# One register load for two tiles' experts, a new order of the front with second banks, two tables of places, and 12 row slots

### What does this kernel compute?

```python
x = L0_attn_x                                    # (2, 2048, 256)
# _L0_attn_ref: a scan of 2048 steps, then C, D and a layer norm
state = jnp.tanh(state @ A.T + xb_t)             # state (2, 128)
out = jnp.einsum('bsn,dn->bsd', states, C) + D * x
attn = layernorm(out + x) * gamma + beta
x = _layernorm(x + attn, axis=-1)
# _L0_ffn_ref: 8 routed experts in 2 groups of 4, the best group, the top 2 in it, and one shared expert
scores = jax.nn.sigmoid(x @ router_weight.T)
topk_idx = jax.lax.top_k(masked, 2)[1]
y = jnp.einsum('tei,eih->teh', _silu(x @ w_gate) * (x @ w_up), w_down)     # I = 128
routed = jnp.einsum('teh,te->th', y, comb)
shared = _silu(x @ sw_gate) * (x @ sw_up) @ sw_down
x = _layernorm(x + routed + shared, axis=-1)
```

### What was edited?

It does five things. (1) TensorE loads the four expert numbers of two tiles with one load, in the first of the two expert blocks of every second tile. (2) In a period of the front, the first half's output of the shared expert is added (`Z`) ahead of the second half's inner product, the projection of the next group comes before the choice, and the norm is split into `b` and `B`. (3) From group 3 on, the second half of the shared expert and of the transposes has a bank of its own. (4) The table of places is made twice: one for 16 tiles when the groups up to the last but one are placed, one for 27 behind the last. The number of tiles stays 43. (5) All tiles use a ring of 12 row slots in memory that the last group's columns do not touch, where 14 slots over all of it served before, and their loads no longer wait for the last group.

```diff
-    CHECKS = ((G - 1, L + 11),)
+    CHECKS = ((G - 2, 16), (G - 1, 27))
...
-                atoms += [[("W", n), ("H", n + 1)], [("D", g), ("w", g)], [("W", n + 1)]]
+            places = [("E", o)] + [("V", o, t) for t in range(T4)]
+            turn = [[("Y", g, half), ("T", g, half), ("K", g, half)] for half in range(2)]
+            up = [[("U", n), ("s", n)], [("L", g), ("Q", g)], [("U", n + 1), ("s", n + 1)]]
+            if p < G:
+                atoms = [[("M", p), ("r", p)], [("P", o)], *turn, places, [("S", p)], *up, [("b", p)], [("H", n)], [("W", n)],
+                         [("B", p), ("R", p)], [("Z", n)], [("H", n + 1)], [("W", n + 1)]]
                 if p + 1 < G:
                     atoms.append([("A", p + 1)])
-                atoms += [[("X", p, 0), ("X", p, 1)], [("Z", n)], [("Z", n + 1)]]
+                atoms += [[("D", g), ("w", g)], [("X", p, 0), ("X", p, 1)], [("Z", n + 1)]]
+            else:
+                atoms = [[("P", o)], *turn, places, *up, [("N", 0)], [("H", n), ("W", n)], [("H", n + 1)], [("Z", n), ("W", n + 1)],
+                         [("D", g), ("P", g)], [("Z", n + 1)], [("w", g), ("E", g)] + [("V", g, t) for t in range(T4)], [("N", 1)]]
...
-    NEAR, WIDE = 6, 14
+    RING = 12
...
-        x2_turn = ps_x2[:, :].bitcast(F16).rearrange("p (a k t) -> p a k t", a=2, k=KT)
-        ps_gu = bank[6]
+        def x2_turn(g, half):
+            return (bank[1] if half and g >= 3 else ps_x2)[:, :].bitcast(F16).rearrange("p (a k t) -> p a k t", a=2, k=KT)
+        def ps_gu(n):
+            return bank[0] if n % 2 and n >= 7 else bank[6]
...
-                    if j == BEFORE_LAST:
-                        sp.wait_ge(up_done, 2 * G)
-                        sp.wait_ge(logits_done, G)
+                    if j == 0:
+                        sp.wait_ge(up_done, 2 * (G - 1))
+                        sp.wait_ge(logits_done, G - 1)
...
-                    pe.wait_ge(x2_kept, 2 * g + half)
+                    pe.wait_ge(x2_kept, 2 * g + half if g < 3 else 2 * g + half - 1)
...
             def up(n):
                 if n:
-                    pe.wait_ge(h_done, n)
+                    pe.wait_ge(h_done, n if n < 7 else n - 1)
...
             def know(j):
-                pair[j].append(pe.value_load(tabE[0:1, len(pair[j]), j:j + 1], min_val=0, max_val=E - 1))
+                n = min(2, starts[check_of[j] + 1] - j)
+                _, values = nc.values_load_multi_w_load_instructions(tabE[0:1, j:j + n, :].rearrange("p j r -> p (j r)"),
+                                                                     engines=(mybir.EngineType.PE,), min_val=0, max_val=E - 1)
+                for i in range(n):
+                    pair[j + i] = values[2 * i:2 * i + 2]
             def up_tile(j):
                 if j == starts[check_of[j]]:
                     pe.wait_ge(table_ready, check_of[j] + 1)
                     know(j)
-                    know(j)
-                if j == BEFORE_LAST:
+                if j == 0:
                     pe.wait_ge(scaled1, T4 * G)
                     pe.wait_ge(h_done, 2 * G)
                     pe.wait_ge(zbase_done, 2 * G)
+                    pe.wait_ge(slots_ready, G)
...
-                            if m == 3 and j + 1 < starts[check_of[j] + 1]:
+                            if r == 0 and m == 3 and (j - starts[check_of[j]]) % 2 and j + 1 < starts[check_of[j] + 1]:
                                 know(j + 1)
```

More of the change, by code:

```diff
@@ L59, in ssm_moe_kernel @@
     NS_ = 2 * G
-    BEFORE_LAST = starts[-2]
     ENDS = []
@@ L75, in put, with iterations @@
             seq.extend(tokens)
-        def iterations(c):
-            j0, j1 = starts[c], starts[c + 1]
-            for i in range(j0, j1 + 8):
+        def iterations():
+            for i in range(NT + 8):
                 def of(name, lag):
-                    return [(name, i - lag)] if j0 <= i - lag < j1 else []
+                    return [(name, i - lag)] if 0 <= i - lag < NT else []
                 out = of("gp", 1) + of("u", 1) + of("us", 1) + of("uh", 1) + of("v", 2) + of("ve", 2) + of("t", 0) + of("te", 0)
@@ L85, in iterations @@
                 z, y = i - 3, i - 4
-                if j0 <= z < j1 and ENDS[end_of[z]][-1] == z:
+                if 0 <= z < NT and ENDS[end_of[z]][-1] == z:
                     out.append(("rr", end_of[z]))
-                if j0 <= y < j1 and ENDS[end_of[y]][-1] == y:
+                if 0 <= y < NT and ENDS[end_of[y]][-1] == y:
                     out += [("o", j) for j in ENDS[end_of[y]]] + [("os", j) for j in ENDS[end_of[y]]]
[L90 to L95, removed]
+                yield out
         steps = [("scan", i) for i in range(L)]
@@ L104, in plan @@
         scan(4)
-        put(("A", 0), ("M", 0), ("r", 0), ("S", 0), ("B", 0), ("R", 0))
+        put(("A", 0), ("M", 0), ("r", 0), ("S", 0), ("b", 0), ("B", 0), ("R", 0))
         scan(4)
@@ L112, in plan @@
         scan(1)
-        put(("T", 0, 1), ("K", 0, 1), ("B", 1), ("R", 1))
+        put(("T", 0, 1), ("K", 0, 1), ("b", 1), ("B", 1), ("R", 1))
         for atom in ([("U", 0), ("s", 0)], [("L", 0), ("Q", 0), ("H", 0)], [("U", 1), ("s", 1), ("D", 0), ("w", 0), ("H", 1)],
@@ L151, in plan @@
         assert not steps
[L152 to L155, removed]
+        put(*[("ld", j) for j in range(NT)])
+        for it in iterations():
+            put(*it)
         return seq
@@ L160, in tile_bank @@
     def tile_bank(j):
-        return j % 2 if j >= BEFORE_LAST else 0
-    def same_bank_before(j):
-        return next((i for i in range(j - 1, -1, -1) if tile_bank(i) == tile_bank(j)), None)
-    NEAR, WIDE = 6, 14
+        return j % 2
+    RING = 12
     def slot_of(j):
-        return j % NEAR if j < BEFORE_LAST else NEAR + (j - BEFORE_LAST) % WIDE
+        return j % RING
     def use_of(j):
-        return sum(1 for i in range(j) if slot_of(i) == slot_of(j))
-    slots_used = sorted(set(slot_of(j) for j in range(NT)))
+        return j // RING
     with ExitStack() as ctx:
@@ L239, in ssm_moe_kernel @@
         y1 = w32[:, 0:2 * T4 * DM].rearrange("p (a t d) -> p a t d", a=2, t=T4)
-        near = sb("near", [P, 2, W])
         def trow(j):
[L244 to L249, removed]
+            half, s = slot_of(j) // (RING // 2), slot_of(j) % (RING // 2)
+            assert (RING // 2) * W <= (G - 1) * GT
+            return xT[:, half, :, :].rearrange("p l c -> p (l c)")[:, s * W:(s + 1) * W]
         x2T = xT[:, :, :, :].rearrange("p k l c -> p k (l c)")
@@ L304, in ssm_moe_kernel @@
         lookup = sb("lookup", [P, NT, 2, E], F16)
-        tabE = sb("tabE", [P, 2, NT], I32)
+        tabE = sb("tabE", [P, NT, 2], I32)
         tabR = sb("tabR", [P, NT], I32)
@@ L363, in ssm_moe_kernel @@
             sem("up_done"), sem("silu_done"), sem("h_done"), sem("down_done"), sem("zbase_done"))
-        row_in = {s: sem(f"row_in{s}") for s in slots_used}
-        out_sent = {s: sem(f"out_sent{s}") for s in slots_used}
+        row_in = [sem(f"row_in{s}") for s in range(RING)]
+        out_sent = [sem(f"out_sent{s}") for s in range(RING)]
         tx_turned, tx_kept, tup_done, tsilu_done, th_ready, th_turned, th_kept, ty_done = (
@@ L394, in ssm_moe_kernel @@
         CHOICE_STEPS, SLOT_STEPS, WEIGH_STEPS = 13, 3, 5
-        sl_a, sl_b, sl_t = near[:, 0, 0:DM], near[:, 0, DM:2 * DM], near[:, 1, 0:DM]
-        sl_s = near[:, 1, DM:DM + P]
+        sl_ab = tsg[:, :, :, :].rearrange("p a r i -> p (a r i)")
+        sl_a, sl_b = sl_ab[:, 0:DM], sl_ab[:, DM:2 * DM]
+        sl_t = th_[:, 0, :, :].rearrange("p r i -> p (r i)")
+        sl_s = thT[:, 0, 0, :]
         SL_PE, SL_ACT, SL_DVE, SL_POOL = 4 + 2 * E1, 3 + E1, 41 + 2 * E1, 9
@@ L461, in _ @@
                     load_tile(token[1])
-            for s in slots_used:
+            for s in range(RING):
                 sp.wait_ge(out_sent[s], 16 * sum(1 for j in range(NT) if slot_of(j) == s))
@@ L563, in turn_x2 @@
                         for k in range(KT):
-                            last = pe.transpose(x2_turn[:, a, k, t * P:(t + 1) * P],
+                            last = pe.transpose(x2_turn(g, half)[:, a, k, t * P:(t + 1) * P],
                                                 rows16[:, g * T4 + 2 * half + t, a, k * P:(k + 1) * P], ident16[:, :])
@@ L604, in up @@
                         for pw, px in ((0, 0), (0, 1), (1, 0)):
-                            last = pe.matmul(ps_gu[:, i * 2 * P:(i + 1) * 2 * P], w16[:, pw, E, k, i, :], cols[:, px, k, :],
+                            last = pe.matmul(ps_gu(n)[:, i * 2 * P:(i + 1) * 2 * P], w16[:, pw, E, k, i, :], cols[:, px, k, :],
                                              start=(m == 0), stop=(m == 3 * KT - 1))
@@ L621, in turn_tile @@
                 pe.wait_ge(row_in[slot_of(j)], 16 * (use_of(j) + 1))
-                before = same_bank_before(j)
-                if before is not None:
-                    pe.wait_ge(tx_kept, before + 1)
+                if j >= 2:
```

(36 more changed lines are left out.)

### Where does the old version spend its time?

One profiled execution on the slowest core, in us unless ns is written; L12 is line 12 of the kernel. 1 busy time (PEld: TensorE's weight loads), 2 busy tenths in 40 slices (PEclk: granted clock), 3 DMA queues, 4 the chain that ended last, 5 costly groups with the idle time before them and its releaser, 6 DMA issues.

```text
span 425.7 us, 7668 instructions
## 1 busy us (share of the span) xinstructions
PE 302.2 (71%) x2237; PEld 231.5 (54%) x2237; DVE 234.7 (55%) x928; ACT 152.6 (36%) x354; POOL 138.7 (33%) x237
## 2 busy tenths in 40 slices
PE   6999979857476746765470578778788788778760
PEld 5989979746364635564350345555555555455440
DVE  4659764575857484748559144454454454454450
ACT  2554164440514142323420124444444444444440
POOL 3020121421515060606123003434434434444462
PEclk9999999997886697669565699999999999999995
DMA  7998000110202020202022742233223223320000
GB/s 211 310 291 315 2 0 2 52 51 0 103 0 103 0 102 0 102 2 102 0 103 104 225 127 75 80 92 103 92 94 101 87 93 103 94 63 24 18 29 2
DMA packets 21002, 36.80 MB, mean 86 GB/s; under 512 B 3029, under 2 KB 9694, under 8 KB 20961
## 3 DMA queue, kind: packets, MB, share of 16 engines
q1 hardware_dynamic: 16336, 23.50, 18.7%
q0 software_dynamic: 4624, 12.79, 8.1%
HBM read 20.00 MB, written 17.71 MB: 89 GB/s over the span
## 4 chain that ended last, share of the span: by engine, by line
PE 59%; DVE 14%; issue 11%; ACT 5%; SPq 4%; DMA 3%; POOL 2%; POOLq 1%; DVEq 0%
PE bank L657 19%; PE bank L678 9%; PE bank L605 5%; PE bank L549 4%; PE bank L552 4%; PE bank L511 4%; PE bank L617 4%; PE bank L516 3%; PE bank L564 2%; SPq L415 2%; PE bank L628 2%; ACT xT L798 2%; PE bank L669 2%; DVE w L1002 2%; DVE rows L1176 1%
## 5 line engine op out<-in xcount | busy, mean ns | idle before, releaser
L657 PE MATMUL bank<-w,xTt 128*128 x516 | 79.2, 278 | 36.6 <-issue 31.7
L657 PEld LDWEIGHTS bank<-w,xTt 128*128 128x128 f16 x516 | 38.8, 98 | 81.4 <-issue 76.3
L1195 DVE SCALAR_TENSOR_TENSOR th_<-bank,tw,tsg 128x128 f32<-128x128 f32 x86 | 26.2, 347 | 78.7 <-ACT tsg L822 78.7
L1371 POOL TENSOR_TENSOR rstd<-mv,eps 128x2 f32<-128x2 f32 (+2 forms) x38 | 9.5, 250 | 168.7 <-DVE mv L988 88.7
L1404 POOL DMA_INDIRECT out_dram<-xT,where x43 | 43.9, 1021 | 56.6 <-ACT xT L834 49.9
L822 ACT ACTIVATE tsg<-bank,g_un 128x256 f32<-128x256 f32 x43 | 20.4, 473 | 100.7 <-PE bank L657 100.7
L617 PE MATMUL bank<-wd,h 128*128 128x256 f32 x64 | 24.3, 518 | 32.5 <-DVE rows L1176 32.5
L678 PE MATMUL bank<-wd,thT 128*128 x172 | 46.8, 394 | 0.2 <-ACT thT L828 0.2
L1390 POOL DMA_INDIRECT xs_dram<-rows,slot_i x32 | 33.0, 1030 | 30.0 <-DVE slot_i L1083 13.2
L511 PE MATMUL bank<-xT,BT 128*128 128x128 f32 x256 | 40.1, 280 | 0.0
L798 ACT ACTIVATE xT<-bank 128x1024 f16<-128x1024 f16 x16 | 16.4, 1022 | 58.2 <-PE bank L564 58.2
(11 more groups left out here) (180 smaller groups left out, 529.7 us busy)
## 6 DMA issues: line engine op xcount, KB each, us to landing
xT<-xs_dram SPq DMA_DIRECT2D x43, 262.0 KB, 2.7
rows<-in_L_attn_x_dram SPq DMA_DIRECT2D x7, 512.0 KB, 5.7
xs_dram<-cmp SPq DMA_DIRECT2D x1, 3144.0 KB, 14.7
wd<-in_L_ffn_w_down_dram SPq DMA_DIRECT2D x1, 1024.0 KB, 8.9
out_dram<-xT,where POOLq DMA_INDIRECT x43, 2.5
rows<-in_L_attn_x_dram SPq DMA_DIRECT2D x2, 256.0 KB, 3.2
xs_dram<-rows,slot_i POOLq DMA_INDIRECT x32, 3.0
xs_dram<-cmp SPq DMA_DIRECT2D x1, 262.0 KB, 15.6
```

Of the source, the lines that this page charges most:

```text
L657: last = pe.matmul(ps_tu(j)[:, r, :, :].rearrange("p w i -> p (w i)"), xTt[:, j % 2, 2 * px + k, :], w16[:, pw, bass.ds(e, 1), k, :, :].re ...
L1195: stt(th_[:, j % 2, r, :], ps_tu(j)[:, r, 1, :], tw[:, j % 4, r:r + 1], tsg[:, j % 2, r, :], ALU.mult, ALU.mult).then_inc(th_ready, 1)
```

### How fast was the old version?

| | before |
|---|---|
| median of 3 runs | 430.69 us |
| profiled execution, its own time | 427.52 us |
| its span | 425.7 us |
| TensorE matmul busy | 302.2 us (71%) |
| VectorE busy | 234.7 us (55%) |
| ScalarE busy | 152.6 us (36%) |
| GpSimd busy | 138.7 us (33%) |
| mean granted TensorE clock | 0.891 |

### What was expected?

TensorE was taken to bound the tiles, a serial chain over TensorE, ScalarE and VectorE the front. From 430.7 us, 19 (loads), 18 (front) and 8 (boundary) came off: 385.7, predicted as 386 us, range 375 to 401.

### Did it help?

Faster: a run takes 13.8% less time than it did.

The changed kernel takes 371.09 us (median of 10 runs, 368.37 to 374.24), the kernel before 430.08 us in the same comparison: the ratio is 0.8616, with a 95% interval of 0.859 to 0.8642. The profiled execution took 370.15 us with a span of 368.4 us; busy are TensorE 280.6 us, VectorE 238.0, ScalarE 153.7 and GpSimd 138.7, and the mean granted clock is 0.933 (0.891 before). Each profile is of a single execution, and that of the kernel before, 427.52 us, is shorter than any of its ten runs (429.72 to 430.99 us). Lengths of stretches taken from two profiles are therefore good to about 2 us.

The account below looks back on a forecast made before the run.

Parts of the forecast that it names:

- The front: Front's serial chain, 21 us a period: addition comes ahead, choice runs beside next projection; 3 us a period, 18 us in all.
- the loads: Tiles' register loads: 84 stalls of 0.38 us become about 20; 14 to 24 us go of 31.7, taken as 19.
- the boundary: Between last group and tiles: first 16 tiles' rows are there early, two tiles' matmuls run beside the second table; 8 us.
- the floor: VectorE's own work in a front period, 13 of every 20 us, taken as the limit to shortening it.
- My strongest way to the other side: Four-value load stalls in proportion, tiles win nothing; first table on last group's chain, front only moves waits: 433 us; slower 0.02.
- Twelve slots instead of 14: Row slots of the tiles: fewer should cost nothing, since a tile's load lands in 2.7 us.
- The second banks: In the front, they take off part of waits of 7.7 and 2.9 us, within the front's 18 us.

### Why was the prediction wrong, point by point?

The time was forecast at 386 us (375 to 401) and is 371.1 against 430.1 before. The direction and the stretches were right; the size of the largest term was not. The front gave 18.1 us more than forecast, the loads 4.3 less and the boundary 0.1 more.

**The main cause of the outcome is one place in VectorE's order.** In the kernel before, VectorE added the first half's shared output only behind the choice of experts, and the second down projection, and with it the next projection, stood waiting for that addition, 31.1 us in six periods. With only this addition moved ahead in the kernel before, it took 404.3 us instead of 430.6; with only this addition put back behind the choice in the changed kernel, it took 397.3 instead of 371.1. Both ways it is worth 26 us. The other parts, each put back alone in the changed kernel, cost 15.3 us (expert numbers loaded one by one), 9.2 (one table behind the last group) and 7.9 (no second banks). With the 26.2 us that makes 58.6 of the 59.0: each difference is good to 1 or 2 us, and within that no overlap shows. The addition and the banks share the front; the others act in stretches of their own. The projection's place ahead of the choice in the list did nothing by itself, since TensorE issues only the one and VectorE only the other.

**The front was put at 18 us and gave 36.1** (from 128.5 to 92.4 us between the second and the last group's first up projection). This is the step that failed: I took 3 us a period, and 6.0 came, 4.1 of idle time and 1.9 of faster matmuls. It failed at two places:

- I set the gain of that wait (5.2 us in each of six periods) against a new one, of the second inner product, which now stands behind the addition, and named VectorE's 13 of every 20 us as the floor. The new wait is real but small, 7.3 us in six periods, 1.2 us each. The floor was well read but far off: a period of 21.4 us may lose 8 before it comes to 13. It is near now. VectorE is busy for 13.3 of each 15.4 us, in the last two periods for 13.2 of 14.2 and 13.1 of 14.0, and the largest wait of TensorE left in the front is one for VectorE, 12.1 us in six periods (8.8 before).
- I summed idle time alone and left TensorE's clock out, although the page showed it at 5 to 9 tenths in just that stretch. The same 616 matmuls took 78.9 us of the front before and take 67.6 now, 11.3 us less, at a granted clock of 0.88 instead of 0.78. Of the 36.1 us, 24.8 are idle time and 11.3 are faster matmuls. The last number varies: in two more kernels with the same front (loads one by one, one table) the idle time is the same within 0.1 us, and the matmuls are 10.0 and 8.9 us faster than before. That the clock counts by itself shows in a kernel before whose waits were filled with matmuls that nobody reads: more work, no wait removed, the front's clock at 0.82, its own matmuls busy for 3.6 us less, and 1.2% less time (interval 0.6 to 1.8%). The two levels are 1.2 and 2.4 GHz. In the kernel before, the down projection takes 1.03 us ahead of a wait of 5.81 us and 2.04 us behind it, and the pairs of projection matmuls after it 1.06 us first and 0.60 us later (timeline of TensorE):

```profile
154.72 1.03 PE L617 MATMUL bank<-wd,h 128*128 128x256 f32 x4
161.56 2.04 PE L617 MATMUL bank<-wd,h 128*128 128x256 f32 x4 [5.81 <-DVE rows L1176]
163.40 1.06 PE L549 MATMUL bank<-CT,states 128*128 128x256 f32 x2
...
166.19 0.60 PE L549 MATMUL bank<-CT,states 128*128 128x256 f32 x2
```

The granted clock in the same trace is 1.00 up to 158.0 us, 0.50 from 161.5 to 165.1 and 1.00 again from 166.2: it fell while TensorE stood idle and rose after it had worked. The Trainium skill, "TensorE: Matmul & The Clock Gate", Part 1, says the same in general: the array's clock is halved by default, and activity releases it. The trace agrees: four matmuls of the same form take 2.04 us behind that wait and 1.03 us ahead of it.

**The loads were put at 19 us and gave 14.7** (the stretch from the third tile's matmuls to the end, 180.1 to 165.4 us, and again 180.1 with the loads one by one). The stall was mis-sized: I expected 0.4 to 0.9 us for a load of four values, and it is 1.3 us against 0.38 for one, so that only 5.2 of the 31.7 us of stalls went. My strongest way to the other side, a stall in proportion to the values with nothing won, came close in its first half: over three times the stall for four times the values. Each value still needs its own 148 ns of register arithmetic and 18 ns of bounds check in the queue, and only the load itself (333 ns for four, 301 for one) is shared. Its second half did not follow, because of a term that I had not seen: a block of 12 matmuls takes 1.48 us in one piece and 1.83 in three. With 20 breaks where there were 84 the expert matmuls are busy for 69.8 us instead of 79.2, and these 9.4 us and the 5.2 of stalls are 14.6 together. The Trainium skill, "TensorE: Matmul & The Clock Gate", "Step-by-step: what each phase is for", says that in a stream one matmul's drain overlaps the next one's fill. The trace agrees in that each of these matmuls is recorded as 0.273 us long while in a piece one starts every 0.11 us; what the extra 0.17 us of a break consists of it doesn't show, since the profile models the ends of matmuls.

**The boundary was put at 8 us and gave 8.1** (33.1 to 25.0 us from the last group's first up projection to the third tile's matmuls). With one table of 43 tiles behind the last group it is 33.3 us again, with a wait of 14.2 us for the first tile's rows. The first table does not fall wholly where VectorE waits: the last group's first down projection waits 3.0 us for an inner product that stands behind it. It pays nevertheless.

**Twelve slots instead of 14 cost nothing that shows**, as forecast: with 12 slots and the loads one by one the stretch to the end is 180.1 us, and 180.1 to 181.6 in three kernels with 14.

The second banks, for which I had named no sum of their own, brought 7.9 us. In the front they took 6.0 us off the transposes' wait for ScalarE; the up projection's waits stayed at 2.4 to 2.6 us. The split of the norm was not tried by itself. The front of the changed kernel without second banks is 2.3 us shorter than that of the kernel before with the addition alone moved (99.9 against 102.2 us), but only 0.7 us of it are idle time, and 2.3 us lie between executions of one and the same front. What the split brings stays open; what can be seen of it is little.

### What carries over to other kernels?

When one engine's in-order list holds a long chain that nobody waits for yet, look at what stands behind it in that list: one short addition moved ahead of the choice was worth 26 of the 59 us, with no work removed. When a change takes idle time from TensorE in a stretch that runs below full clock, add the busy time at the higher clock to the sum; here it was a quarter to a third of the front's gain. A floor of 13 us says how far a period can shrink and not how much of it a change takes: read the gain from the wait. And a batched register load saves interruptions of the matmul stream rather than stall time, since the work per value stays: count both, or count from the start of one matmul to the start of the next.

### What did the runs show of the hardware that I had not expected?

- A register load for TensorE is 301 ns for one value and 333 ns for four, but with 151 and 4 x 148 ns of register arithmetic behind it; the stall that is seen grows from 0.38 to 1.3 us. With the tail of a matmul that the break lays bare it is 0.52 or 0.61 us for one value and 1.51 for four.
- Extra matmuls in TensorE's waits, 11.6 us of them, made the whole kernel 1.2% faster, since the useful ones behind them ran at a higher clock.
- Three kernels with the same front idle in it for 24.7 to 24.8 us and are busy in it for 67.6 to 70.0: what varied from one execution to the next was the granted clock, 0.88 to 0.84.
